# A decoder in five instruction queues: the order of the stages on every engine laid out anew

### What is the reference?

```python
x = x + _L0_attn_ref(_layernorm(x), ...)        # state-space convolution by FFT, two GELU branches, a product
x = x + _L0_xattn_ref(_layernorm(x), ctx, mask) # cross attention, 16 heads of 8, softmax with a mask
x = x + _L0_ffn_ref(_layernorm(x), ...)         # low-rank feed-forward with GELU, rank 32
x = x + _L1_attn_ref(_layernorm(x), ...)        # self attention: softmax of f f' plus a distance bias
x = x + _L1_xattn_ref(_layernorm(x), ctx, ...)  # linear attention on elu + 1 features, then a layernorm
x = x + _L1_ffn_ref(_layernorm(x), ...)         # gated feed-forward, x, weights and hidden rounded to FP4 in blocks of 16
```

### What does the change do?

Only the strings in `ORDER` change, on all five engines, and with them the banks behind the TensorE stages. The stages themselves, their semaphores, tiles and data are untouched. The durations of transfers that the trace shows were used to lay out the orders. The parts of the diff around the queries, keys and tables, and around the loads (other lines left out):

```diff
     "tensor": """
-        keys.0@0 keys.1@1 taps_sum@2 taps_spectrum@3 any_rows@2 spectra.0@0 turn0.0@3 spectra.1@4 turn0.1@5
...
-        queries.0@0 gates.3@6 values.0@2 values.1@0 turn1.1@7 turn1.2@3 pen_turn@4 queries.1@7 queries.2@3
-        kv_rows.0@7 kv_rows.1@6 kv_rows.2@5 finals.3@4 kv_rows.3@3 peaks.000@4 peaks.001@0 values.2@2
-        peaks.002@1 peaks.003@7 peaks.010@0 kv_sums.0@4 peaks.011@1 values.3@7 turn1.3@6 peaks.012@0 peaks.013@1
-        peaks.100@6 queries.3@0 kv_sums.1@4 peaks.101@2 peaks.102@1 peaks.103@6 turn_shifts.0@3 peaks.110@5
+        keys.0@0 keys.1@1 taps_sum@2 taps_spectrum@2 spectra.0@0 spectra.1@3 turn0.0@2 spectra.2@4 turn0.1@0
...
+        gates.2@3 inverse.2@0 turn0.3@3 any_rows@2 inverse.3@7 mixes.1@2 mixes.2@0 mixes.3@7 turn1.0@3 gates.3@4
+        queries.0@6 finals.1@4 finals.2@7 finals.3@6 values.0@4 values.1@7 kv_rows.0@6 kv_rows.1@1 turn1.1@3
+        turn1.2@0 queries.1@2 queries.2@0 kv_rows.2@3 turn1.3@0 queries.3@0 peaks.000@7 peaks.001@0 peaks.002@4
+        peaks.003@2 peaks.010@6 peaks.011@5 kv_rows.3@7 kv_sums.0@4 kv_sums.1@1 peaks.012@4 peaks.013@2
+        peaks.100@7 peaks.101@3 peaks.102@1 peaks.103@0 peaks.110@6 peaks.111@5 values.2@4 turn_shifts.0@5
     "vector": """
-        add0.2 stats1.2 moments1.2 shift1.1 split_biases.4 query_bias.0 shift1.2 table_step.00 table_step.01
-        table_step.02 query_bias.1 query_bias.2 gating.3 pen_copy add0.3 stats1.3 moments1.3 peak.000 peak.001
-        shift1.3 key_features.0 peak.002 peak.003 peak.010 peak.011 key_features.1 peak.012 peak.013
+        split_biases.1 any_copy split_biases.2 shift1.0 table_step.00 split_biases.3 split_biases.4 pen_copy
+        gating.1 gating.2 table_step.01 table_step.02 query_bias.0 gating.3 add0.1 add0.2 add0.3 stats1.1
+        moments1.1 stats1.2 stats1.3 moments1.2 shift1.1 moments1.3 shift1.2 query_bias.1 query_bias.2 shift1.3
+        query_bias.3 table_step.03 peak.000 peak.001 key_features.0 peak.002 key_features.1 peak.003
+        table_step.04 table_step.05 table_step.06 table_step.07 table_step.08 key_features.2 table_step.10
+        table_step.11 table_step.12 peak.010 peak.011 peak.012 peak.013 table_step.13 peak.100 table_step.14
     "gpsimd": """
-        value_zeros.2 value_zeros.3 rstd1.1 bias0.3 rstd1.2 value_zeros.4 query_left.0 value_zeros.5 query_low.0
-        value_zeros.6 value_zeros.7 value_ones key_left.1 query_left.1 query_left.2 query_low.1 key_low.1
-        query_low.2 rstd1.3 bias1.0 bias1.1 bias1.2 bias1.3 query_left.3 query_low.3 rstd2.0 bias2.0 rstd2.1
+        bias0.1 bias0.2 bias0.3 y_sin.3 rstd1.0 value_zeros.4 value_zeros.5 bias1.0 query_left.0 query_low.0
+        rstd1.1 rstd1.2 rstd1.3 value_zeros.6 key_left.1 value_zeros.7 value_ones query_left.1 bias1.1
+        query_left.2 query_low.1 query_low.2 bias1.2 key_low.1 query_left.3 bias1.3 query_low.3 rstd2.0 bias2.0
     "sync": """
-        load_ctx load_states load_x.0 load_x.1 load_split load_keys load_mask load_x.2 load_x.3 load_first
-        load_rows load_early load_gu_high load_late store_keys.00 store_keys.01 store_keys.02 load_gu_low
+        load_ctx load_split load_states load_x.0 load_mask load_keys load_x.1 load_x.2 load_x.3 load_first
+        load_gu_high load_gu_low load_early load_rows store_keys.00 store_keys.01 store_keys.02 load_late
         place_keys.0 place_parts store_queries.00 store_queries.01 store_queries.02 store_keys.10
-        store_queries.10 place_queries.0 store_queries.11 store_keys.11 store_queries.12 store_queries.20
-        store_queries.21 store_queries.22 store_keys.12 place_queries.1 place_queries.2 place_keys.1
-        store_shifts.0 store_queries.30 place_shifts.0 store_queries.31 store_queries.32 place_queries.3
+        place_queries.0 store_queries.10 store_queries.11 store_queries.12 store_keys.11 store_keys.12
+        store_queries.20 place_queries.1 store_queries.21 store_queries.22 place_keys.1 place_queries.2
+        store_queries.30 store_shifts.0 store_queries.31 store_queries.32 place_shifts.0 place_queries.3
```

More of the change, by code:

```diff
@@ L73 @@
[L73 to L92, removed]
@@ L93 @@
-    "vector": """
[L94 to L98, removed]
-        add0.2 stats1.2 moments1.2 shift1.1 split_biases.4 query_bias.0 shift1.2 table_step.00 table_step.01
-        table_step.02 query_bias.1 query_bias.2 gating.3 pen_copy add0.3 stats1.3 moments1.3 peak.000 peak.001
-        shift1.3 key_features.0 peak.002 peak.003 peak.010 peak.011 key_features.1 peak.012 peak.013
[L102 to L125, removed]
-        gating5.11 gating5.20 h_peaks.11 h_inverses.10 h_peaks.20 h_scales.11 gating5.21 h_scales.20
-        h_inverses.11 h_inverses.20 h_peaks.21 gating5.30 h_scales.21 h_inverses.21 h_adding.10 gating5.31
-        h_adding.11 h_peaks.30 h_adding.20 h_peaks.31 h_taking.20 h_scales.30 down_add.0 h_inverses.30
-        h_scales.31 h_inverses.31 h_adding.21 h_taking.21 down_add.1 h_adding.30 h_taking.30 h_adding.31
-        h_unscaling.30 h_taking.31 h_unscaling.31 down_add.2 down_add.3""",
@@ new lines @@
+        keys.0@0 keys.1@1 taps_sum@2 taps_spectrum@2 spectra.0@0 spectra.1@3 turn0.0@2 spectra.2@4 turn0.1@0
+        inverse.0@5 turn0.2@2 spectra.3@0 mixes.0@4 gates.0@5 gates.1@3 pen_turn@6 inverse.1@7 finals.0@2
+        gates.2@3 inverse.2@0 turn0.3@3 any_rows@2 inverse.3@7 mixes.1@2 mixes.2@0 mixes.3@7 turn1.0@3 gates.3@4
+        queries.0@6 finals.1@4 finals.2@7 finals.3@6 values.0@4 values.1@7 kv_rows.0@6 kv_rows.1@1 turn1.1@3
+        turn1.2@0 queries.1@2 queries.2@0 kv_rows.2@3 turn1.3@0 queries.3@0 peaks.000@7 peaks.001@0 peaks.002@4
@@ new lines @@
+        peaks.003@2 peaks.010@6 peaks.011@5 kv_rows.3@7 kv_sums.0@4 kv_sums.1@1 peaks.012@4 peaks.013@2
+        peaks.100@7 peaks.101@3 peaks.102@1 peaks.103@0 peaks.110@6 peaks.111@5 values.2@4 turn_shifts.0@5
+        peaks.112@6 peaks.113@5 values.3@4 peaks.200@4 peaks.201@5 peaks.202@6 peaks.203@4 peaks.210@5
+        peaks.211@0 peaks.212@6 turn_shifts.1@4 peaks.213@1 scores.000@4 scores.001@0 scores.002@6 scores.003@4
+        scores.010@1 scores.011@0 scores.012@6 weigh.00@4 turn_shifts.2@1 peaks.300@5 scores.013@3 peaks.301@4
@@ new lines @@
+        peaks.302@0 peaks.303@5 peaks.310@6 turn_raw.00@3 peaks.311@4 peaks.312@0 peaks.313@5 weigh.01@6
+        scores.100@4 scores.101@0 scores.102@5 scores.103@4 turn_raw.01@6 scores.110@1 scores.111@0 turn_on.00@3
+        turn_on.01@6 scores.112@4 scores.113@5 scores.200@6 project.0@1 weigh.10@0 scores.201@5 turn_shifts.3@1
+        scores.202@4 scores.203@6 weigh.11@1 turn2.0@0 scores.210@4 scores.211@6 scores.212@0 scores.213@4
+        rank.0@1 weigh.20@6 turn_raw.10@1 turn_raw.11@4 ffn_hidden.0@0537 weigh.21@2 turn_on.10@5 lows.0@4
@@ new lines @@
+        turn_on.11@7 scores.300@5 scores.301@6 scores.302@4 project.1@7 turn_raw.20@2 turn_raw.21@3 ffn_out.0@0
+        scores.303@7 scores.310@5 scores.311@0 scores.312@4 scores.313@7 weigh.30@5 turn_on.20@4 turn_on.21@3
+        weigh.31@0 turn3.0@7 project.2@3 turn2.1@4 features.0@7 turn_raw.30@3 turn_raw.31@0 energies.0@4
+        turn_on.30@3 turn_on.31@7 rank.1@0 feature_rows.0@3 project.3@7 turn2.2@5 turn_e.0@4 rank.2@0
+        ffn_hidden.1@4537 self_out.0@2 turn2.3@6 ffn_hidden.2@4152 lows.1@3 rank.3@7 kv_sums.2@1 ffn_out.1@3
@@ new lines @@
+        ffn_hidden.3@7564 lows.2@0 lows.3@2 turn_weight.0@4 ffn_out.2@6 turn4.0@0 turn3.1@5 ffn_out.3@2
+        turn_weight.1@0 features.1@6 lin_queries.0@5 energies.1@2 feature_rows.1@6 turn3.2@5 numerators.0@7
+        turn3.3@3 features.2@5 lin_out.0@6 features.3@3 turn_e.1@4 energies.2@0 self_out.1@4 feature_rows.2@1
+        feature_rows.3@3 energies.3@6 turn_e.2@0 self_out.2@1 turn_e.3@0 turn4.1@6 self_out.3@1 lin_queries.1@0
+        turn_weight.2@6 kv_sums.3@3 turn_weight.3@1 turn_weight.4@4 turn_weight.5@5 turn_weight.6@7 turn4.2@6
@@ new lines @@
+        numerators.1@1 turn_weight.7@7 lin_queries.2@5 lin_out.1@6 numerators.2@3 turn4.3@5 lin_queries.3@1
+        lin_out.2@5 numerators.3@3 turn5.0@1 lin_out.3@6 turn_weight.8@7 gate_up.00@71 gate_up.01@63 turn5.1@1
+        gate_up.10@75 gate_up.11@13 turn5.2@5 gate_up.20@76 gate_up.21@51 turn5.3@3 turn_hidden.00@4
+        gate_up.30@02 gate_up.31@15 turn_hidden.01@0 turn_hidden.10@2 down.0@4 turn_hidden.11@2 down.1@0
+        turn_hidden.20@2 turn_hidden.21@0 down.2@2 turn_hidden.30@0 turn_hidden.31@4 down.3@2""",
@@ new lines @@
+    "vector": """
+        state_weights phases.0 phases.1 stats0.0 phases.2 moments0.0 phases.3 phases.4 phases.5 phases.6
+        exponents phases.7 masks.0 masks.1 masks.2 stats0.1 stats0.2 moments0.1 oscillations stats0.3 moments0.2
+        moments0.3 shift0.0 masks.3 shift0.1 head_ones masks.4 shift0.2 products.0 shift0.3 y_cos.0 products.1
+        products.2 y_cos.1 y_cos.2 products.3 gating.0 y_cos.3 add0.0 stats1.0 split_biases.0 moments1.0
+        split_biases.1 any_copy split_biases.2 shift1.0 table_step.00 split_biases.3 split_biases.4 pen_copy
```

(81 more changed lines are left out.)

26 lines of the change are left out of this document (1 added, 25 removed).

### What does the profiler show before the change?

One profiled execution on the slowest core, in us unless ns is written; L12 is line 12 of the kernel. 1 busy time (PEld: TensorE's weight loads), 2 busy tenths in 40 slices (PEclk: granted clock), 3 DMA queues, 4 the chain that ended last, 5 costly groups with the idle time before them and its releaser, 6 DMA issues.

```text
span 173.2 us, 3356 instructions; the slowest of 8 cores (166.3 to 173.2 us)
## 1 busy us (share of the span) xinstructions
PE 138.1 (80%) x1078; PEld 98.0 (57%) x1078; DVE 124.3 (72%) x406; ACT 121.4 (70%) x309; POOL 80.1 (46%) x125
## 2 busy tenths in 40 slices
...
GB/s 119 150 277 325 87 74 170 13 199 237 147 187 146 35 149 16 4 9 6 6 0 4 2 0 4 0 0 0 6 0 0 0 0 0 0 2 2 30 34 62
...
## 3 DMA queue, kind: packets, MB, share of 16 engines
...
## 4 chain that ended last, share of the span: by engine, by line
PE 46%; DVE 17%; ACT 17%; DMA 8%; issue 7%; POOL 2%; SPq 1%; DVEq 0%; POOLq 0%
PE bank L664 5%; PE bank L645 4%; PE bank L649 4%; PE bank L522 4%; DMA all_keys<-in_all_keys 3%; DVE nm L1001 3%; DMA q<-s_q 3%; ACT xn L280 3%; DVE wide L975 3%; PE bank L622 3%; PE bank L846 3%; PE bank L626 2%; PE bank L594 2%; PE bank L505 2%; PE bank L826 2%
## 5 line engine op out<-in xcount | busy, mean ns | idle before, releaser
L270 POOL TENSOR_TENSOR n_rs<-n_mv,neg_half 128x2 f32<-128x2 f32 x28 | 20.0, 719 | 57.6 <-DVE n_mv L265 56.3
L1001 DVE TENSOR_REDUCE nm<-bank 128x4 f32<-128x480 f32 x32 | 19.3, 650 | 8.6 <-PE bank L626 8.6
L280 ACT ACTIVATE xn<-x,n_nb,n_rs 128x128 f32<-128x128 f32 x40 | 17.5, 492 | 7.3 <-DVE n_nb L274 7.3
L1302 ACT ACTIVATE probs<-bank 120x512 f32<-120x512 f32 x32 | 16.7, 614 | 6.5 <-PE bank L649 6.2
L622 PE MATMUL bank<-pen,identb 128*128 128x480 bf16 x32 | 12.3, 383 | 5.9 <-issue 3.2
L826 PE MATMUL bank<-guT,xT 128*128 128x352 f32 x32 | 12.3, 527 | 4.8 <-ACT dnT L1370 3.3
L957 DVE TENSOR_TENSOR x<-bank,x 128x256 f32<-128x256 f32 x12 | 5.0, 420 | 12.6 <-PE bank L690 7.0
L257 DVE BATCH_NORM_STATS2 n_st<-x 128x6 f32<-128x128 f32 x48 | 11.4, 279 | 2.8 <-DMA x<-in_x 2.5
L649 PE MATMUL bank<-q,k 100*128 100x128 bf16 x128 | 12.4, 218 | 0.0
L626 PE MATMUL bank<-k,q 96*128 96x240 bf16 x64 | 12.3, 274 | 0.0
L645 PE MATMUL bank<-penT,identb 128*128 128x512 bf16 x32 | 12.2, 381 | 0.1
...
## 6 DMA issues: line engine op xcount, KB each, us to landing
...
all_late<-in_all_late SPq DMA_DIRECT2D x1, 883.0 KB, 10.1
...
```

The lines of the kernel that those rows point to most:

```text
L270: pool.tensor_tensor(self.rs[:, g, :], self.mv[:, g, :, 1], self.half[:], ALU.pow).then_inc(self.rstd_ready, 1)
L280: last = act.activation(out[:, b, :], x[:, b, :], ACT.Identity, bias=self.nb[:, g, b:b + 1], scale=self.rs[:, g, b:b + 1])
L1001: dve.tensor_reduce(nm[:, g, b, :, 2 * i:2 * i + 2].rearrange("p j s -> p s j"), banks.of["peak", u][:, 0:4 * LC].rearrange("p (s j k) -> ...
L1302: act.activation(probs[:, j % 2, 4 * i:4 * i + 4, :].rearrange("p h q -> p (h q)"), banks.of["score", u][0:LC, :], ACT.Exp, scale=float(HD ...
```

### How fast was the old version?

| what | value |
|---|---|
| time, median of 3 runs (lowest to highest) | 175.06 us (174.29 to 175.57) |
| time of the profiled execution | 174.95 us |
| span of its slowest core, core 4 (all: 166.3 to 173.2) | 173.2 us |
| busy: TensorE, VectorE, ScalarE, GpSimd | 138.1, 124.3, 121.4, 80.1 us |
| chain that ended last: TensorE, VectorE, ScalarE, DMA, issue | 46, 17, 17, 8, 7% of the span |
| placing of one group's queries, 384 KB, issue to landing, median | 6.1 us |
| load of the late weights, 883 KB, issue to landing | 10.1 us |

### What was expected?

Waits were taken as the bound: query transfers before about 65 us, TensorE without slack after. Terms -0.5 - 2.0 - 0.4 + 0.5 gave -2.4, taken as -2.5: 172.6 us, range 168.8 to 176.8.

### Faster or slower?

Run time went up by 6.5%.

The changed kernel is slower: 185.98 us (median of 6 runs, 185.59 to 187.0) against 174.68 us before (6 runs, 173.7 to 175.57). The ratio is 1.065, with a 95% interval of 1.060 to 1.070. The forecast was 172.6 us, on the other side. The profiled execution took 186.43 us.

A forecast was written before the change was run, and what follows sets the result against it.

The forecast's parts named there:

- VectorE takes most table steps between 42 and 60 us into idle time that it had: VectorE, 42 to 60 us: most table steps fit its existing idle time; no cost was entered in the sum.
- GpSimd makes the second part of the keys later, and with the order of two placings that gives 0.5 us back: GpSimd runs key_low.1 after query_low.2, and place_keys.1 goes out ahead of place_queries.2: 0.5 us lost.
- The first and second group's queries arrive earlier: 0.5, 0.4 and 2.0 us off: Before 65 us: query_left.0 and query_low.0 adjacent 0.5, any_rows product off the first chain 0.4, group 1 placed earlier 2.0.
- The 2.0: Group 1 placed after one store of group 2 instead of three: about 1.0 off, up to 2 with earlier start.
- TensorE has no slack from 65 us on, so it keeps what it gains before: TensorE, busy 14.95 of 15.00 us from 65 to 80, should mostly keep what it gains before 65 us.
- The clock may give back a little: TensorE's granted clock: named as the reason for taking -2.5 us instead of the summed -2.4.
- The strongest way to a slower time: the late weights land near 30 us and block table_step.00, 178 us: Late weights issued some 10 us later hold up VectorE's queue; first queries 2 to 4 us late; slower overall 0.23.
- Nothing from the tail: After 130 us the order is merely reshuffled, so no gain was counted there.

### Why was the prediction wrong?

The main cause of the slower time (185.98 us against 174.68) is VectorE's new order between 42 and 61 us. Nothing is earlier in front of it: TensorE's first product for the score maxima starts at 41.7 us in both kernels (all marks here are medians over the eight cores). VectorE then reduces these maxima, and the change puts other work among and ahead of the reductions. The first table step waits on every core 2.24 us for the last part of keys that GpSimd now makes later, so the first reduction starts at 44.6 us instead of 42.3. On the slowest core VectorE then works from 45.23 to 60.66 us with hardly a gap, 6.2 us of it on table steps. TensorE's next product needs the maxima and waits 5.4 us on that core; it starts at 59.5 us instead of 51.3. After the idle time TensorE runs at 1.2 GHz instead of 2.4, there until 69 us, and the first product of the second scores pass (first scores) starts at 69.0 us instead of 58.0. Of the 12.7 us that the median core loses, 11.0 are lost here.

Runs show the parts. With the table steps put back behind the reductions in the changed kernel, and the wait for the keys gone with them, the first scores started at 62.7 us and the kernel took 182.16 us, 5.1% over before instead of 6.5%. With VectorE's stage key_features.2, whose input came late, moved behind reductions too, they started at 60.0 us, and it took 181.15 us (3.9% over). With only the table steps moved, in the kernel before, the first scores came 3.6 us later and it took 2.3% longer. And with 24 unneeded products in TensorE's wait, the clock stayed at 1.00 and TensorE got from the end of the wait to the scores in 6.0 us instead of 9.5; the kernel took 183.23 us, 5.5% over. Mending VectorE's order gives back about 9 of the 11 us at the scores, but not half of the loss in time: that part is lost again behind, as told below.

Point by point:

- *VectorE takes most table steps between 42 and 60 us into idle time that it had.* This is the step that failed. The only row given for it has VectorE busy 5.38 us of 10 between 45 and 55 us. But that was one core, the slowest, delayed there by its own wait for a transfer: from 50 to 55 us its VectorE was busy 1.13 us, on the other seven cores 3.8 to 5.0 (the kernel before, that core and core 2, in each row the busy us and instructions of TensorE, its weight loads, VectorE, ScalarE and GpSimd, then clock, DMA share, GB/s):

```profile
50.00:55.00 5.00, 3.69 (x15) 2.68 (x16) 1.13 (x4) 0.94 (x4) 0.00 (x0) 0.66 1.14 188
50.00:55.00 5.00, 4.12 (x30) 2.65 (x29) 4.64 (x11) 2.49 (x9) 1.33 (x2) 1.00 0.89 150
```

  Over the eight cores VectorE had 2.4 us free from 42 to 60 us (median; 0.9 to 6.1), and 1.4 from 45 to 60, not the 6.2 that the steps take. The Trainium skill says, in "Trainium Architecture — The Big Picture", section "Inside one NeuronCore", that each engine has its own instruction stream and that they meet only through semaphores. The traces agree: VectorE waited 2.24 us at the table step for GpSimd, with reductions behind it whose products were done; and in the kernel with the table steps put back it waited 1.57 us at key_features.2 for ScalarE, with reductions behind it.
- *GpSimd makes the second part of the keys later, and with the order of two placings that gives 0.5 us back.* Too small, as this is what the table step waited for: the first reduction came 2.3 us later, by this wait and the step itself.
- *The first and second group's queries arrive earlier: 0.5, 0.4 and 2.0 us off.* None of it arrived. Group 0's placing was issued 1.2 us earlier, but its first product started at 41.7 us as before; group 1's placing was issued 1.5 us later, and its first product started at 50.1 us instead of 48.7. The 2.0 was also the upper end of what the forecast had worked out, as the row it names (four stores issued in 2.67 us) gives 1.3 for two stores. And transfers no longer bounded the stretch: with SyncE's queue wholly as before, on top of the table steps put back and key_features.2 moved, the ratio was 1.040 against 1.039.
- *TensorE has no slack from 65 us on, so it keeps what it gains before.* It kept the loss: 11.0 us late at the first scores, 10.4 us late at the first gate_up product (the first product of the last block). But the stretch is not bound by TensorE alone. With the table steps behind the reductions it waited 2.7 us for VectorE between the first and the last scores product, where it waited 0.0 us before (the new order of TensorE asks for one of VectorE's results two scores products earlier than the old one did, and 13 table steps stand ahead of it), and the stretch grew from 29.8 to 33.1 us. So a part of what the earlier scores won was lost again: with the steps behind these waits too, the scores started at 59.9 us, but only 2.9 of the 6.5 points of the loss were gone.
- *The clock may give back a little.* It took. TensorE's granted clock was 0.50 and 0.54 in the two stretches of 5 us from 60 to 70 us on the slowest core. The section "What's actually happening" of the page "TensorE: Matmul & The Clock Gate" in the Trainium skill says that the throttled state is the default and that activity releases it; the run with the 24 added products agrees (1.00 in both stretches). The slow clock cost about 3.5 us at the start of the scores.
- *The strongest way to a slower time: the late weights land near 30 us and block table_step.00, 178 us.* Slower it was, but not in this way. They were issued at 17.54 us, took 7.8 us and not 10.1, and nothing waited for them.
- *Nothing from the tail.* It lost 2.3 us: behind the first gate_up product 35.1 us against 32.8. With the old orders up to 105 us and the new ones behind it was 35.2 us, with the new orders up to 105 us and the old ones behind 32.6. The timeline of the changed kernel's slowest core shows part of it, eight gate_up products twice in 5.03 us, where eight take 2.60 us at full clock:

```profile
148.97 5.03 PE L826 MATMUL bank<-guT,xT 128*128 128x352 f32 x8 [2.44 <-ACT dnT L1370]
...
156.28 5.03 PE L826 MATMUL bank<-guT,xT 128*128 128x352 f32 x8 [0.55 <-ACT xT L1221]
```

Before, only the first group of eight ran slow (4.1 to 5.0 us by core). Here the second did too on four of the eight cores, and these are the four slowest (183.6 to 184.6 us against 178.5 to 181.7).

What stays open: with the table steps behind both waits and key_features.2 later the kernel is still 3.6% over before. About 1.9 us of that lie ahead of the first scores, about 2 between scores and gate_up, 1.2 behind. A kernel with the old orders from 105 us on too was no faster (1.041). What is left would then lie in the new orders of TensorE, ScalarE and GpSimd in the front and middle; that is not shown, as no run took them apart.
